# First stage's end by halves of the batches, and the slots' norm, transposes and copies in other places

## The diff under test

In a1 the down product, the residual add, the statistics, the norm, the transposes, the query, the scores, the maximum, the exponentials, their transposes, the copies, the last product and the last residual add are each done for batches 0 and 1, then for 2 and 3, in separate banks of PSUM. The statistics of m1's norm follow each half. On TensorE the values of block 1's attention come ahead of the transposes, and the values of a3 (`v3`) after the last product; the second run of warming matmuls in a1 is gone. ScalarE takes `high(0)` and the third key copy ahead of the half copies. The slots' statistics go from a1 to step 5 of m1 on VectorE and their norm from a1 to step 3 of m1 on GpSimd; their transposes and the two copies go to the head of a2, where they take the place of the eight matmuls `warm(1, 8)`. VectorE's add for `v3` and GpSimd's split of it go to the head of m1. The semaphore counts and the order tables are changed to match, and the slots' statistics have another place in SBUF. The core of the diff:

```diff
-            pool.wait_ge(*ready("slot_mv"))
-            pool.tensor_tensor(SRS, SRS, EXPO[:, :], ALU.pow).then_inc(by("slot_rs"), 1)
-            pool.wait_ge(*ready("slot_rs"))
-            for k in range(8):
-                last = pool.tensor_scalar(SE[:, k, :], SE[:, k, :], SMV[:, k, 0:1], SRS[:, k:k + 1], ALU.subtract, ALU.mult)
-            last.then_inc(by("slot_xn"), 1)
-            rstd(a1, "a1", 2)
 ...
-            pool.wait_ge(*ready("v3"))
-            split("a3", V32[0:S2])
+            for h in range(2):
+                pool.wait_ge(sem["a1_mv"], 3 * h + 9)
+                pool.tensor_tensor(ARS[:, 2 * h:2 * h + 2], AVE[:, 2 * h:2 * h + 2], EXPO[:, 0:2], ALU.pow).then_inc(sem["a1_rs"], 1)
 ...
                 rstd(v, "mn")
+                pool.wait_ge(*ready("v3"))
+                split("a3", V32[0:S2])
 ...
+                        pool.wait_ge(*ready("slot_mv"))
+                        pool.tensor_tensor(SRS, SRS, EXPO[:, :], ALU.pow).then_inc(by("slot_rs"), 1)
+                        pool.wait_ge(*ready("slot_rs"))
+                        for k in range(8):
+                            last = pool.tensor_scalar(SE[:, k, :], SE[:, k, :], SMV[:, k, 0:1], SRS[:, k:k + 1], ALU.subtract, ALU.mult)
+                        last.then_inc(by("slot_xn"), 1)
 ...
-            for k in range(NK):
+            for k in range(2):
                 keys("a2", k)
             def high(k):
                 act.wait_ge(*ready("beta_ps"))
                 act.wait_ge(*ready("w1g", k + 1))
                 act.activation(W1S[:, E1 // 2 * k:E1 // 2 * k + E1 // 2, 0:F1], W1G, ACT.Copy).then_inc(by("w1h"), 1)
-            wait("xn_ps", 3)
-            copy(ANT[:, :, :], bank4(0), "a1_xnt")
+            high(0)
+            keys("a2", 2)
+            for h in range(2):
+                wait("xn_ps", 3 + h)
+                copy(ANT[:, 2 * h:2 * h + 2, :], half4(h), "a1_xnt")
+            for h in range(2):
+                wait("t_ps", h + 1)
+                act.activation(AQT[:, 2 * h:2 * h + 2, :], half4((2, 7)[h]), ACT.Copy,
+                               scale=float(D) ** -0.5).then_inc(sem["a1_copied"], 1)
             wait("v1_ps")
-            copy(V1[0:S2, :, :], bank4(2, D, S2), "a1_copied")
-            wait("t_ps")
-            act.activation(AQT[:, :, :], bank4(1), ACT.Copy, scale=float(D) ** -0.5).then_inc(sem["a1_copied"], 1)
-            high(0)
-            wait("nm", 2)
-            for b in range(NB):
-                last = act.activation(SS[:, b, :], SS[:, b, :], ACT.Exp, bias=NM1[:, b:b + 1], accum_out=SM1[:, b:b + 1])
-            last.then_inc(sem["a1_p"], 1)
+            copy(V1[0:S2, :, :], bank4(3, D, S2), "a1_copied")
+            keys("a2", 3)
+            for h in range(2):
+                wait("nm", 2 * h + 2)
+                for b in (2 * h, 2 * h + 1):
+                    last = act.activation(SS[:, b, :], SS[:, b, :], ACT.Exp, bias=NM1[:, b:b + 1], accum_out=SM1[:, b:b + 1])
+                last.then_inc(sem["a1_p"], 1)
+            for h in range(2):
+                wait("pt_ps", h + 1)
+                copy(PTT[0:S2, 2 * h:2 * h + 2, :], half4((2, 3)[h])[0:S2], "a1_copied")
             for k in range(NK):
                 keys("a3", k)
-            wait("pt_ps")
-            copy(PTT[0:S2, :, :], bank4(0, N, S2), "a1_copied")
-            act.wait_ge(*ready("sgb"))
-            for k in range(2):
-                act.wait_ge(*ready("set_ps", k + 1))
-                act.activation(SET[:, 512 * k:512 * k + 512], bank(5 + k), ACT.Identity, bias=SGB[:, 1:2],
-                               scale=SGB[:, 0:1]).then_inc(by("set"), 1)
 ...
+                if stage == "a2":
+                    act.wait_ge(*ready("sgb"))
+                    for k in range(2):
+                        act.wait_ge(*ready("set_ps", k + 1))
+                        act.activation(SET[:, 512 * k:512 * k + 512], bank(5 + k), ACT.Identity, bias=SGB[:, 1:2],
+                                       scale=SGB[:, 0:1]).then_inc(by("set"), 1)
 ...
+                            if s == 11:
+                                act.wait_ge(*ready("va3", 2))
 ...
-                after("dn_ps")
-                dve.tensor_tensor(x[:, :, :], bank4(1), x[:, :, :], ALU.add).then_inc(sem["a1_x"], 1)
-                after("x", 2)
-                stats(v, "a1", 2, x)
-                norm(v, "a1", 2, x)
+                for h in range(2):
+                    at = slice(2 * h, 2 * h + 2)
+                    after("dn_ps", h + 1)
+                    dve.tensor_tensor(x[:, at, :], half4(1 + h), x[:, at, :], ALU.add).then_inc(sem["a1_x"], 1)
+                    after("x", 2 + h)
+                    for b in (2 * h, 2 * h + 1):
+                        last = dve.bn_stats(AST[:, b, :], x[:, b, :])
+                    last.then_inc(sem["a1_mv"], 1)
+                    after("mv", 3 * h + 7)
+                    dve.memset(PASS[:, 2:3], 0.0)
+                    for b in (2 * h, 2 * h + 1):
+                        last = dve.bn_aggr(AMV[:, b, :], AST[:, b, :])
+                    last.then_inc(sem["a1_mv"], 1)
+                    after("mv", 3 * h + 8)
+                    dve.tensor_scalar(AVE[:, at], AMV[:, at, 1], LN_EPS, None, ALU.add).then_inc(sem["a1_mv"], 1)
+                for h in range(2):
+                    after("rs", 3 + h)
+                    for b in (2 * h, 2 * h + 1):
+                        dve.tensor_scalar(AN[:, b, :], x[:, b, :], AMV[:, b, 0:1], ARS[:, b:b + 1], ALU.subtract,
+                                          ALU.mult).then_inc(sem["a1_xn"], 1)
                 dve.wait_ge(*ready("beta_ps"))
                 dve.tensor_tensor(B1P[:, :], bank(6, 136, 136 + 4 * E1), vec("b1", 0, 4 * E1), ALU.add)
                 dve.tensor_copy(CSB[:, :], bank(6, 168, 168 + E3)).then_inc(by("b1p"), 1)
-                after("s_ps")
-                dve.tensor_tensor(SS[:, :, :], bank4(3, S2), MB1[:, :].unsqueeze(1).to_broadcast([128, NB, S2]),
-                                  ALU.add).then_inc(sem["a1_nm"], 1)
-                after("nm", 1)
-                dve.tensor_reduce(NM1[:, :], SS[:, :, :], AX.X, ALU.max, negate=True).then_inc(sem["a1_nm"], 1)
+                for h in range(2):
+                    at = slice(2 * h, 2 * h + 2)
+                    after("s_ps", h + 1)
+                    dve.tensor_tensor(SS[:, at, :], PS[:, h, 0:2 * S2].rearrange("p (b n) -> p b n", b=2),
+                                      MB1[:, :].unsqueeze(1).to_broadcast([128, 2, S2]), ALU.add).then_inc(sem["a1_nm"], 1)
+                    after("nm", 2 * h + 1)
+                    dve.tensor_reduce(NM1[:, at], SS[:, at, :], AX.X, ALU.max, negate=True).then_inc(sem["a1_nm"], 1)
                 low(0)
-                dve.wait_ge(*ready("v3_ps"))
-                dve.tensor_tensor(V32[0:S2], bank4(4, D, S2), BC[0:S2, BV3, :].unsqueeze(1).to_broadcast([S2, NB, D]),
-                                  ALU.add).then_inc(by("v3"), 1)
-                after("p")
-                step(dve.reciprocal(RM1[:, :], SM1[:, :]))
-                after("pv_ps")
-                for b in range(NB):
-                    last = dve.scalar_tensor_tensor(x[:, b, :], bank(1, 128 * b, 128 * b + 128), RM1[:, b:b + 1],
-                                                    x[:, b, :], ALU.mult, ALU.add)
-                last.then_inc(sem["a1_done"], 1)
+                for h in range(2):
+                    after("p", h + 1)
+                    step(dve.reciprocal(RM1[:, 2 * h:2 * h + 2], SM1[:, 2 * h:2 * h + 2]))
+                    after("pv_ps", h + 1)
+                    for b in (2 * h, 2 * h + 1):
+                        dve.scalar_tensor_tensor(x[:, b, :], bank(h, N * (b % 2), N * (b % 2) + N), RM1[:, b:b + 1],
+                                                 x[:, b, :], ALU.mult, ALU.add).then_inc(sem["a1_done"], 1)
+                    for b in (2 * h, 2 * h + 1):
+                        after("done", b + 1)
+                        last = dve.bn_stats(AST[:, b, :], x[:, b, :])
+                last.then_inc(sem["mn_mv"], 1)
 ...
-                    head(s, v, x, 1e-6, "a1_done")
+                    head(s, v, x, 1e-6)
+                    if s == 0:
+                        dve.wait_ge(*ready("v3_ps"))
+                        dve.tensor_tensor(V32[0:S2], bank4(7, D, S2), BC[0:S2, BV3, :].unsqueeze(1).to_broadcast([S2, NB, D]),
+                                          ALU.add).then_inc(by("v3"), 1)
 ...
+                    if s == 5:
+                        for k in range(8):
+                            last = dve.bn_stats(SST[:, k, :], SE[:, k, :])
+                        last.then_inc(by("slot_stats"), 1)
+                        dve.wait_ge(*ready("slot_stats"))
+                        for k in range(8):
+                            last = dve.bn_aggr(SMV[:, k, :], SST[:, k, :])
+                        last.then_inc(by("slot_aggr"), 1)
+                        dve.wait_ge(*ready("slot_aggr"))
```

(106 more changed lines are left out.)

## The computation

```python
# block 0, feed-forward: h = bitlinear(x, w_fc) + gate * (x @ v.T @ fast_b.T @ u.T)
r = jnp.maximum(h, 0.0)
x = x + _bitlinear(r * r, w_proj)                       # the "down product"

# block 1, attention (one head of 128, 120 keys)
q = _layernorm(x)
scores = jnp.einsum('bto,bso->bts', q @ Wq.T, ctx @ Wk.T) / np.sqrt(128)
scores = jnp.where(mask[None, :, :] == 0, -jnp.inf, scores)
x = x + jnp.einsum('bts,bso->bto', jax.nn.softmax(scores, axis=-1), ctx @ Wv.T)

# block 1, feed-forward: layer norm, 8 experts of 512, top 2 of 8 gates (the "first mixture", m1)
# block 2, attention (16 heads; stage a2), then feed-forward (stage m2), which uses
se = _layernorm(slot_embeds, slot_g, slot_b) * scale    # 16 x 64 slots of 128
# block 3, attention (a3), whose values are ctx @ L3_Wv + bv, then feed-forward (m3)
```

## Baseline

| what | value |
|---|---|
| time, median of 2 runs | 330.99 us (330.57 to 331.41) |
| profiled execution: its time, its span on the slowest core | 332.68 us, 330.9 us |
| spans of the 8 cores | 325.6 to 330.9 us |
| busy share: TensorE, VectorE, ScalarE, GpSimd | 84%, 67%, 54%, 38% |
| chain of waits that ended last, by engine | TensorE 57%, VectorE 19%, ScalarE 11%, GpSimd 4% |

### Its profile

One profiled execution on the slowest core, in us unless ns is written; L12 is line 12 of the kernel. 1 busy time (PEld: TensorE's weight loads), 2 busy tenths in 40 slices (PEclk: granted clock), 3 DMA queues, 4 the chain that ended last, 5 costly groups with the idle time before them and its releaser, 6 DMA issues.

```text
span 330.9 us, 6720 instructions; the slowest of 8 cores (325.6 to 330.9 us)
## 1 busy us (share of the span) xinstructions
PE 278.2 (84%) x2634; PEld 197.3 (60%) x2634; DVE 221.5 (67%) x564; ACT 178.6 (54%) x360; POOL 124.7 (38%) x139
## 2 busy tenths in 40 slices
PE   2778498777999999898977896899988788889993
PEld 2554236463888889445652674678876577546662
DVE  3497883545596777665565898667826665668995
ACT  2211232553688888266734985376691588046551
POOL 3236164328100000245804532555521296225662
PEclk9895959979999999999959999699999755699999
DMA  7995000006035563000000000000000000000000
GB/s 163 289 332 213 1 0 0 3 0 243 16 103 198 217 246 129 0 2 2 3 3 0 0 0 2 0 3 5 2 0 2 2 2 3 0 2 1 2 0 34
DMA packets 3590, 18.38 MB, mean 56 GB/s; under 512 B 823, under 2 KB 1119, under 8 KB 2023
## 3 DMA queue, kind: packets, MB, share of 16 engines
q1 hardware_dynamic: 3415, 17.71, 16.4%
q10 hardware_dynamic: 144, 0.25, 0.2%
HBM read 17.69 MB, written 0.26 MB: 54 GB/s over the span
## 4 chain that ended last, share of the span: by engine, by line
PE 57%; DVE 19%; ACT 11%; issue 5%; POOL 4%; DMA 3%; SPq 0%; DVEq 0%; ACTq 0%; POOLq 0%
PE PS L1861 8%; PE PS L1954 3%; DMA ROW<-in_rows 3%; ACT MA L758 3%; DVE MA L1134 3%; PE PS L1471 2%; PE PS L2021 2%; PE PS L1852 2%; PE PS L2017 2%; PE PS L2018 2%; PE PS L1475 2%; PE PS L1848 2%; PE PS L1849 2%; POOL MA L466 2%; PE PS L1477 2%
## 5 line engine op out<-in xcount | busy, mean ns | idle before, releaser
L1861 PEld LDWEIGHTS PS<-W,MA 128*128 128x128 f32 x224 | 29.4, 192 | 4.0
L500 POOL TENSOR_TENSOR MA<-MA 120x1024 f16<-120x1024 f32 x12 | 26.2, 2189 | 12.4 <-ACT MA L698 12.3
L1861 PE MATMUL PS<-W,MA 128*128 128x128 f32 x224 | 29.5, 275 | 0.0
L721 ACT ACTIVATE MA<-PS,B1P 128x512 f32<-128x512 f32 x32 | 21.8, 681 | 8.6 <-PE PS L1861 5.1
L1134 DVE TENSOR_REDUCE MA<-PS 128x4 f32<-128x480 f32 x32 | 19.3, 651 | 10.1 <-PE PS L1714 10.1
L488 POOL TENSOR_TENSOR ARS<-AVE,EXPO 128x2 f32<-128x2 f32 x4 | 3.2, 795 | 60.6 <-DVE AVE L923 60.6
L544 POOL TENSOR_TENSOR MA<-MA 128x512 f16<-128x512 f32 x16 | 18.6, 1161 | 16.2 <-ACT MA L844 16.2
L555 ACT ACTIVATE ANT<-PS 128x256 f32<-128x256 f32 (+2 forms) x15 | 6.4, 426 | 25.8 <-PE PS L1664 8.4
L692 ACT ACTIVATE MA<-PS 120x1024 f32<-120x1024 f32 x16 | 16.4, 1025 | 4.8 <-PE PS L1748 3.7
L850 ACT ACTIVATE MA<-PS 128x512 f32<-128x512 f32 x16 | 9.6, 597 | 13.8 <-PE PS L2021 13.8
L1471 PE MATMUL PS<-SELX 128*128 128x512 f16 x50 | 15.4, 441 | 1.3 <-ACT SET L642 1.3
(11 more groups left out here) (378 smaller groups left out, 886.8 us busy)
## 6 DMA issues: line engine op xcount, KB each, us to landing
AA<-in_split SPq DMA_DIRECT2D x9, 1024.0 KB, 4.9
W<-in_w SPq DMA_DIRECT2D x2, 2048.0 KB, 19.2
MA<-in_mid SPq DMA_DIRECT2D x1, 1216.0 KB, 11.9
ROW<-in_rows SPq DMA_DIRECT2D x1, 512.0 KB, 7.8
SELX<-in_select SPq DMA_DIRECT2D x1, 512.0 KB, 17.0
EAR<-in_early SPq DMA_DIRECT2D x1, 384.0 KB, 4.8
X<-in_x SPq DMA_DIRECT2D x1, 256.0 KB, 3.1
LAT<-in_late SPq DMA_DIRECT2D x1, 256.0 KB, 17.0
```

The source lines that it names most:

```text
L500: pool.tensor_tensor(ETL[u % 3][0:S2], ET[u % 2][0:S2], ETH[u % 3][0:S2], ALU.subtract).then_inc(sem["at_etl"], 1)
L721: act.activation(HID[:, c, :], bank(5 + (4 * e + c) % 3), ACT.Relu, scale=1.0 / WS, bias=B1P[:, 4 * e + c:4 * e + c + 1]).then_inc(sem["m1 ...
L1861: last = mm(bank((4, 0)[(e - 1) % 2], N * b, N * b + N), HID[:, c, N * b:N * b + N], W2[:, e - 1, c, :], start=(c == 0 and b == 0), stop=( ...
```

## Measured

Change in run time: -1.4%.

| | before | changed |
|---|---|---|
| first chip: median | 331.45 us (10 executions, 330.57 to 332.77) | 327.3 us (11 executions) |
| ratio, first chip | | 0.9864, interval 0.9838 to 0.9889: 4.5 us less |
| second comparison, another chip | 331.81 us (median of 5) | 328.56 us (median of 3), ratio 0.9908, interval 0.9876 to 0.994: 3.1 us less |
| profiled execution: time, span | 332.68, 330.9 us | 325.18, 323.4 us |
| busy: TensorE, VectorE, ScalarE, GpSimd | 84, 67, 54, 38% | 84, 69, 55, 40% |

The kernel is faster by 1.4%, less than the 2.0% forecast. Ratios, and the differences in us given with them, compare the means of the executions that count; the two medians of the first chip lie 4.15 us apart.

The account below looks back on a forecast made before the run. No engine is full where the change acts; a chain crossing TensorE, ScalarE, VectorE and GpSimd was taken as the bound. 3 + 3.9 + 0.6 - 0.5 - 0.3 = 6.7 us off 330.99 gave 324.3 us, range 321.5 to 328.

Parts of the forecast that it names:

- The exponentials end 3 us earlier, by halves: First stage's end, from the down product's start: halves bring the end of the exponentials 3 us earlier.
- The product ends 3.9 us sooner after the exponentials: First attention's product: 5.9 us after the exponentials becomes about 2, without the third attention's values and key copies between.
- Adds and statistics by halves, 0.6 less: Behind the first attention's product: adds and statistics done by halves give 0.6 us.
- Late key copies hold the warming matmuls ahead of the mixture's transposes, +0.5: Mixture's head: key copies that now come late hold the warming matmuls ahead of its transposes, costing 0.5 us.
- Nothing is given back in the mixture: Mixture behind the first stage: its 48 us are bound by TensorE, GpSimd nearly idle, so no gain is lost.
- The slots bring little by themselves: First stage: the slots' norm ends at 52.07, before the down product at 54.56; moving it by itself brings little.
- Their copies cost 0.3 us in the second attention's head: Second attention's head: slots' copies come before the query's copy, behind transposes replacing warming matmuls; counted +0.3 us.
- The rival: Second attention: without eight warming matmuls the granted clock falls, its 34 us grow, about 333 us; slower by over 2%: 0.05.
- the second term: First attention's product: the 3.9 us less forecast from the end of the exponentials to the product's end.

Follow-up runs that it names:

- the first four experiments: Changed kernel with slots' norm back, third attention's values ahead, or GpSimd held back; kernel before with new order alone: ratios 0.9824, 0.9927, 0.9863, 1.0016.

## Afterwards

### Why the prediction was right in direction and too large

The cause of the gain: the first stage's end, from the start of the down product to the mixture's first hidden activation, went from 28.06 to 22.99 us, 5.07 us less, on every core whose matmuls there ran at the full clock (an undisturbed core), because its steps run by halves of the batches and because the attention's product no longer waits for the values and keys of the third attention. Measured for the kernel: 4.5 us less (ratio 0.9864), and 3.1 us less (0.9908) on another chip, against a forecast of 6.7.

Where the 5.07 us come from: 3.18 from the down product to the first exponential (14.41 to 11.23), 2.59 from the end of the exponentials to the end of the attention's product (4.26 to 1.67), 0.53 up to the mixture's norm; less 0.20 in the residual adds by halves and 1.03 in the gates' norm. Another 0.60 us is lost ahead of the down product. By the rows its other end lies within the 3.18: before, GpSimd's gain of the mixture's weights lay beside the norm behind the down product, which took 1.71 us for 1.11 us of work; now it lies beside the norm ahead of it.

- The exponentials end 3 us earlier, by halves: right, 3.18 us. The kernels with the slots' norm alone or the product's order alone changed back keep it; the ones on whole batches (the new order alone, the slots' part alone) have 14.4 us. No kernel undid the halves of this stretch alone, so its sources within it (halves, the earlier gain of the weights on GpSimd, the other place of one value product) are told from the timelines, not parted by a run.
- The product ends 3.9 us sooner after the exponentials, because the third attention's values and keys no longer stand ahead of it: the mechanism was right. With them put back ahead, and all else as changed, the kernel took 334.0 us beside 336.99 before, and the stretch 4.24 us again. **The size is the step that missed.** The durations were read on the slowest core, where the granted clock sat at 1.2 GHz on just these matmuls (1.96 and 1.91 us; 1.13 and 1.06 on another core). The stretch took 5.89 us there, and 4.26 on six of eight cores. The term is 2.6 us for the typical core; with the order alone, on whole batches, an undisturbed core has 1.7 of it. The slow cores of that execution do have 4.2 to win, as no core of the changed kernel had the lower clock there; but that execution took 332.68 us, 1.2 above the kernel's median, and it is the only one of the kernel before with a trace.
- Adds and statistics by halves, 0.6 less: 0.33 net.
- Late key copies hold the warming matmuls ahead of the mixture's transposes, +0.5: it didn't happen. From the mixture's norm to the end of its transposes there were 1.49 us before and 1.58 after.
- Nothing is given back in the mixture, since GpSimd is nearly idle there: true for its body (52.25 and 52.26 us), wrong for its head. GpSimd's split of the third attention's values came to lie beside VectorE's norm for the gates, which went from 1.70 to 2.74 us and held the low half of the input; and without the slots' norm in front of it, the gain of the weights came to lie beside the norm ahead of the down product, 1.11 to 1.71 us. With GpSimd held back in both places these norms took 1.11 us each. That kernel gained no more (4.6 us, ratio 0.9863, on another chip): GpSimd's work then fell on the gates' chain, and the mixture was 1.33 us longer. The Trainium skill states in "SBUF — State Buffer", section "Who interferes with whom", that VectorE in a mode that takes two ports, which `tensor_scalar` can enter, and GpSimd exclude each other for a whole instruction; the trace agrees in kind (1.11, 1.70 and 2.74 us for the same four instructions), and no run here shows the mode.
- The slots bring little by themselves: right. With their norm back in the first stage and the rest as changed, the ratio was 0.9824, 5.9 us less; with their part alone one execution took 334.09 us beside 331.81. Their copies cost 0.3 us in the second attention's head: they cost nothing (6.86 us from the mixture's last product to the first maximum, before and after).
- The rival, a fall of the clock in the second attention after the eight warming matmuls went, didn't come: the head's stretch is the same, and the body took 30.05 to 30.6 us after, 30.05 to 30.9 before.

With the second term at 2.6, 0.33 for the adds, no cost for the late key copies or the head, and 1.03 and 0.60 taken off for the two collisions, the same sum gives 3.18 + 2.59 + 0.33 - 1.03 - 0.60 = 4.5 us, as measured on the first chip. That this agrees to a tenth is partly luck. In the second comparison the median core gained 5.0 us and the slowest 3.1, and the metric is the slowest of eight; on the chip of the other experiments the kernel with the slots' norm back gained 5.6 on the median core and 5.9 on the slowest. Something outside the sum takes part: the changed kernel's profile lacks a stretch of 1.2 GHz in the second mixture on five of its eight cores, where all eight of the kernel before have one, and these five take about 1 us less from there to the end. That would widen the distance between the median and the slowest core (1.9 us before, 3.9 after, in the second comparison). Whether the change brings this about, and whether it explains that distance, is open: no run controlled the clock.

### What to carry to other kernels

Before a duration goes into a sum, look at the same instruction on the other cores: two rows of 1.9 us were 1.1 us of work at half clock, and a third of that term wasn't there to be won on six of eight cores. What keeps a product waiting is found by moving the fillers of a gap behind it; halving the step gave nothing while they stood ahead of it, and 0.9 us once they were gone. And when work of GpSimd is moved, look at which VectorE instructions it will lie beside at its new place.

### What the runs showed of the hardware

The same four norm instructions of VectorE (128 x 128 each) took 1.11 us alone, 1.70 beside GpSimd's multiplication by a scalar, and 2.74 beside its cast and subtraction.

How many cores' matmuls a lower clock meets differed with the order of the instructions. From the down product to the first hidden activation stretches of 1.2 GHz lengthened the way on two of eight cores before, on six with the new order alone, and on none in two profiled executions of the changed kernel; the other two were profiled once each.

On the chip of the first four experiments the last stage ran in part at 0.81 of the clock, on all eight cores; the two profiles of the first chip show 0.5 and 1 alone. Core 0 in the kernel with the slots' norm back (columns: stretch, length, busy time of TensorE, weight loads, VectorE, ScalarE and GpSimd, granted clock, DMA share, GB/s):

```profile
285.00:296.00 11.00, 11.00 (x93) 6.75 (x93) 9.55 (x23) 6.07 (x11) 6.56 (x6) 1.00 0.00 0
298.00:311.00 13.00, 13.00 (x105) 8.21 (x104) 10.11 (x24) 6.52 (x12) 6.17 (x6) 0.81 0.01 1
```

In the changed kernel on the first chip the stretch 298 to 311 was at 1.00 with 118 matmuls instead of 105. In the kernel with the slots' norm back, four cores had such stretches in the first mixture too, which took 54.3 to 54.9 us there instead of 52.26. The Trainium skill, "TensorE: Matmul & The Clock Gate", Part 1, tells of a limit of the current that takes a die to 13/16 of the clock under dense matmuls of three or more cores; the 0.81 agrees with that figure. That load alone brings it isn't borne out here: on the first chip the same stage ran on all eight cores without it. The kernel before took 336.99 us on this chip and 331.45 on the first: ratios, not times, are what can be compared between them.
